# attention1 of a four-layer network in one pass: 8-bit probabilities of two heads per transposing DMA, converted by GpSimd

## The chip, the cores and the metric

One core of one Trainium2 chip runs the whole network in one launch. The metric is the device time of an execution in microseconds; smaller is better. The core has TensorE (PE; PEld are its weight loads), VectorE (DVE), ScalarE (ACT), GpSimd (POOL) and SyncE (SP), which here issues DMAs only.

## What is computed

Four layers, each an attention and a feed-forward part, on x of 1024 tokens (16 x 64) by 256. The change touches only the attention of layer 1:

```python
q  = layernorm(x) @ Wq + bq           # 16 heads of 16, fake-quantised per token and head (127 levels)
k, v = ctx @ Wkv + bkv                # fake-quantised, laid out in the prologue
p  = softmax(q @ k.T / 4)             # each token attends to all 1024 context tokens
p  = fake_quant_unsigned(p)           # round(p / s) * s, s = max(p) / 255
x  = x + (p @ v) @ Wp + bp
```

The largest probability of a row becomes 255: exp(s - max + ln 255), rounded to an integer, is the quantised probability up to a factor, which the division by the sum takes out.

## The kernel before, in words

x stays in SBUF as 8 tiles of 128 tokens by 256. Most stages work on half of it, four tiles, at a time. `program` (L2137) calls each stage twice, once for a half, in the order attention0, ffn0, attention1, ffn1, and so on. Each stage is a block in which every engine has a queue of its own, written by hand, and waits on semaphores that count; a block ends when all its engines have ended.

In `attention1` (L778) a **unit** is one head of one tile: 64 units in a half, 16 in a tile, tile by tile. Before the units stand the layer norm of the four tiles, their transposes by TensorE, the query product and its bias (L985), and the quantising of the first tile's queries (L992 to L1000). The integer queries are laid three times in 48 rows, since keys stand in three parts that add up, and are turned by TensorE (`turn_q`, L896, through bank 7; ScalarE copies them out, L947). For each unit:

- TensorE: scores of 128 tokens by 1024 context tokens (`scores`, L875), into two of six PSUM banks. The three double banks (NS = 3) form a ring, and unit u waits for the exponential of unit u - 3.
- DVE: the largest score of each row (L1007). GpSimd: from it the exponential's bias, one value per row (L860).
- ScalarE: the exponential with its sum, as int16 (L965). DVE: a cast to bf16 two units later (L1013, BACK = 2).
- SP: a DMA that transposes the 128 x 1024 probabilities (L850). TensorE: eight products with the values, weights the transposed probabilities, 16 columns each, into a part of bank 6 (`values`, L885), LAG = 6 units behind the scores.

All these queues are in order, and the work of whole tiles is written between units by the unit's number h in the tile: `scale_out` (L1017, L1020; h = 5), `turn_out` (L905; 7), `quantised` of the next tile (8), `project` (L912; 9), `add` (L1026; 11) and `turn_q` of the next tile (12). ScalarE's copies belong to them (L947, L953). A function named with j - 1 finishes the tile before. NA = 6 buffers hold biases, probabilities and transposed probabilities.

`Norm` (L74 on; L90, L93, L95, L98 on DVE, L103 on ScalarE) is the layer norm that every stage uses. In attention3 the rows below show GpSimd instructions at L1625, L1629 and L1638.

## Time and profile before

| | us |
|---|---|
| median of 3 runs (1236.8 to 1239.74) | 1238.0 |
| the profiled execution, its own time | 1239.74 |
| its span, first to last instruction | 1237.9 |
| DVE busy in the span | 815.4 (66%) |
| PE busy | 915.5 (74%) |
| ACT busy | 522.4 (42%) |
| POOL busy | 68.8 (6%) |
| attention1, both halves | 272.7 of the span, from 212.96 to 485.63 |

The shares are averages over stages that have different limits, so they don't tell what attention1 waits for. In rows of a timeline the first number is the start in us, the second the time from the first start to the last end of the merged instructions, and the brackets hold the idle time of the engine just before and what ended it. The mean granted clock of TensorE is 0.749 over the span, where 1.00 is 2.4 GHz.

### The profile page before, as it was taken

To read this page: it belongs to the slowest core of one execution; us is meant where nothing else is said; L and a number is where in the kernel's file an instruction comes from. 1 tells how busy PE (TensorE), PEld (TensorE's weight loads), DVE (VectorE), ACT (ScalarE), POOL (GpSimd) and SP (SyncE) were. 2 spreads that over 40 slices of the span, in tenths; PEclk is the share of its full clock that TensorE was granted. 3 is DMA by queue.
4 is the path that set the end of the run, shared out by engine and by line. 5 is a ranking of instruction groups with operands and counts; after the bars stand their busy time and mean duration, and the time that the engine had idled before them with its cause. 6 is when DMAs were issued, how large, how long until landed. Compare 5 with 4: busy or idle time off the path is not lost. (4 is left out here: it accounts for less than half of the span.)

```text
span 1237.9 us, 15644 instructions
## 1 busy us (share of the span) xinstructions
PE 915.5 (74%) x5735; PEld 601.8 (49%) x5735; DVE 815.4 (66%) x1398; ACT 522.4 (42%) x764; POOL 68.8 (6%) x169
## 2 busy tenths in 40 slices
PE   5357865688858884737447999928981899699997
PEld 3246632233232331424336888704540454578886
DVE  5896555899859986676755444465626571477876
ACT  2665323578737773323313443323332244233332
POOL 0000000122202220000000000020002000000000
PEclk9567667655565555767657999958995799589999
DMA  9240000388918884000000000080007100111101
GB/s 326 111 106 1 2 1 1 65 154 151 162 30 156 154 154 69 1 1 1 1 0 1 1 1 1 1 145 11 1 1 131 25 1 1 52 39 52 52 26 35
DMA packets 174252, 68.72 MB, mean 56 GB/s; under 512 B 143072, under 2 KB 169824, under 8 KB 174176
## 3 DMA queue, kind: packets, MB, share of 16 engines
q1 hardware_dynamic: 173760, 67.58, 26.1%
q8 instruction: 46, 0.75, 0.2%
q10 hardware_dynamic: 416, 0.13, 0.1%
q14 instruction: 30, 0.25, 0.1%
HBM read 26.67 MB, written 7.41 MB: 28 GB/s over the span
## 5 line engine op out<-in xcount | busy, mean ns | idle before, releaser
L965 ACT ACTIVATE a_probs_int<-banks,a_bias,a_qscale 128x1024 int16<-128x1024 f32 x128 | 154.0, 1204 | 48.3 <-POOL a_bias L860 48.3
L1007 DVE TENSOR_REDUCE a_top<-banks 128x1 f32<-128x1024 f32 x128 | 155.4, 1216 | 12.6 <-PE banks L875 12.6
L875 PE MATMUL banks<-kT,a_qT 48*128 48x512 bf16 x256 | 127.9, 606 | 29.4 <-ACT a_probs_int L965 16.4
L1722 PE MATMUL banks<-a_e,a_values 128*72 128x256 f32 x512 | 126.9, 392 | 2.2 <-ACT a_out L1764 1.7
L1775 ACT ACTIVATE a_e<-banks 128x1024 f32<-128x1024 f32 x64 | 65.3, 1023 | 127.7 <-PE banks L1701 127.7
L1824 DVE TENSOR_REDUCE a_negtop<-banks 128x4 bf16<-128x1024 f32 x64 | 76.1, 1218 | 55.6 <-PE banks L1690 55.2
L885 PEld LDWEIGHTS banks<-v,a_probsT 128*128 128x128 bf16 x1024 | 37.4, 106 | 114.1 <-DMA a_probsT<-a_probs 67.3
L1722 PEld LDWEIGHTS banks<-a_e,a_values 128*72 128x72 f32 x512 | 69.5, 145 | 45.6 <-issue 16.6
L1690 PE MATMUL banks<-a_kop,a_qop 48*128 48x256 bf16 x256 | 31.1, 336 | 54.0 <-DMA a_qop<-q_parts_dram 43.9
L885 PE MATMUL banks<-v,a_probsT 128*128 128x16 bf16 x1024 | 49.0, 177 | 15.3 <-DMA a_probsT<-a_probs 15.0
L1538 DVE TENSOR_TENSOR f_hidden<-f_gelu,banks 128x512 f32<-128x512 f32 x32 | 22.0, 688 | 55.4 <-ACT f_gelu L1508 55.4
L860 POOL TENSOR_SCALAR a_bias<-a_top,a_qneg 128x1 f32<-128x1 f32 x128 | 46.9, 367 | 200.2 <-DVE a_top L1007 189.8
L1799 DVE RECIPROCAL a_inv<-a_out 8x512 f32<-8x512 f32 x8 | 26.8, 3344 | 46.8 <-ACT a_out L1764 46.7
L2056 DVE SCALAR_TENSOR_TENSOR x<-banks,f_comb,x 128x256 f32<-128x256 f32 x128 | 55.5, 476 | 0.2 <-PE banks L1950 0.2
L1925 PE MATMUL banks<-f_xT_high,f_w_high 128*128 128x512 f32 x136 | 54.7, 402 | 0.4 <-ACT f_score L1972 0.4
L1013 DVE CAST a_probs<-a_probs_int 128x1024 bf16<-128x1024 int16 x128 | 53.2, 415 | 2.1 <-ACT a_probs_int L965 2.1
L1925 PE MATMUL banks<-f_xT_low,f_w_high 128*128 128x512 f32 x136 | 54.4, 400 | 0.0
L1925 PE MATMUL banks<-f_xT_high,f_w_low 128*128 128x512 f32 x136 | 53.9, 396 | 0.0
L1462 PE MATMUL banks<-f_xT_high,f_w_high 128*128 128x512 f32 x128 | 51.4, 401 | 1.2 <-DVE f_xT_low L1531 1.2
L1462 PE MATMUL banks<-f_xT_low,f_w_high 128*128 128x512 f32 x128 | 51.1, 399 | 0.0
L1462 PE MATMUL banks<-f_xT_high,f_w_low 128*128 128x512 f32 x128 | 50.8, 397 | 0.0
L1690 PEld LDWEIGHTS banks<-a_kop,a_qop 48*128 48x128 bf16 x256 | 9.4, 103 | 79.3 <-issue 59.0
(298 smaller groups left out, 1917.5 us busy)
## 6 DMA issues: line engine op xcount, KB each, us to landing
f_w_raw<-in_L_ffn_experts_gate_up SPq DMA_DIRECT2D x16, 256.0 KB, 2.7
k_parts_dram<-c_parts SPq DMA_DIRECT2D x1, 3072.0 KB, 9.3
a_kop<-k_parts_dram SPq DMA_DIRECT2D x4, 768.0 KB, 10.9
w2T<-in_L_ffn_w_gating SPq DMA_DIRECT2D x2, 1024.0 KB, 10.0
a_probsT<-a_probs SPq DMA_TRANSPOSE x128, 3.4
f_w_raw<-in_L_ffn_experts_down SPq DMA_DIRECT2D x16, 128.0 KB, 2.6
q_parts_dram<-a_parts SPq DMA_DIRECT2D x4, 384.0 KB, 4.9
a_qop<-q_parts_dram SPq DMA_DIRECT2D x8, 192.0 KB, 3.5
```

The source lines that it names most:

```text
L860: nc.gpsimd.tensor_scalar(bias[:, u % NA:u % NA + 1], top[:, u % NA:u % NA + 1], q_neg[:, j, h:h + 1], LN255, ALU.mult, ALU.add).then_inc( ...
L875: mm = nc.tensor.matmul(bank[2 * scores_at(u) + c][:, :], qT[rows, h // 2, j * P:(j + 1) * P], m.kT[rows, h // 2, c * 512:(c + 1) * 512], ...
L885: mm = nc.tensor.matmul(bank[6][:, h * N1:(h + 1) * N1], aT[:, u % NA, c, :], m.v1[:, c, h * N1:(h + 1) * N1], start=(c == 0), stop=(c == ...
L965: nc.scalar.activation(a_int[:, u % NA, :], m.two_banks[scores_at(u)][:, :], ACT.Exp, bias=bias[:, u % NA:u % NA + 1], scale=q_scale[:, j, ...
L1007: nc.vector.tensor_reduce(top[:, u % NA:u % NA + 1], m.two_banks[scores_at(u)][:, :], X, ALU.max).then_inc(s_top, 1)
L1013: nc.vector.tensor_copy(a[:, u % NA, :], a_int[:, u % NA, :]).then_inc(s_a, 1)
L1462: mm = nc.tensor.matmul(bank[2 * gu + n % 2][:, :], left, right, start=(i == 0), stop=(i == len(ops) - 1))
L1722: mm = nc.tensor.matmul(bank[6][0:VC, s * D:(s + 1) * D], values_of[:, j % 2, c, s, h * VC:(h + 1) * VC], e[:, u % NE, e_, c, :], start=(h ...
L1775: nc.scalar.activation(e[:, u % NE, :, :, :].rearrange("p e c n -> p (e c n)"), m.two_banks[place["exp", u]][:, :], ACT.Exp, scale=N3 ** - ...
L1824: nc.vector.tensor_reduce(neg[:, u, :], m.two_banks[n % NB][:, :].rearrange("p (i n) -> p i n", n=D), X, ALU.max, negate=True).then_inc(s_ ...
L1925: mm = nc.tensor.matmul(bank[2 * gu + n % 2][:, :], left, right, start=(i == 0), stop=(i == len(ops) - 1))
L2056: ins = nc.vector.scalar_tensor_tensor(m.x_all[:, t, :], out, comb[:, t, expert - 1:expert], m.x_all[:, t, :], ALU.mult, ALU.add)
```

## The change

attention1 runs once, over 128 units of all eight tiles. ScalarE writes the probabilities as unsigned bytes, two heads interleaved in one int16 buffer, so that one DMA transposes a pair. GpSimd converts the transposed bytes of a pair to bf16 in the order in which they lie, and TensorE takes one head's weights from it with a stride of two elements. DVE no longer casts; it computes the bias (GpSimd did) right behind the largest score. GpSimd also lays the quantised queries a second and third time (DVE did). Both biases, of the queries and of the output, are products of one row on TensorE (they were additions on DVE). Turning x, the query product and the quantising of the next tile stand between the units of each tile. Turning the queries goes through a double bank of the ring. LAG is 10, and the tile work has other places. Semaphores are shared with ffn1, without a barrier in between.

```diff
-    def vector(self, nc, dve, x):
+    def vector_stats(self, nc, dve, x):
...
+    def vector_rstd(self, nc, dve):
         dve.wait_ge(self.s_std, 1)
         nc.vector.reciprocal(self.rstd[:, :], self.std[:, :]).then_inc(self.s_rstd, 1)
         dve.wait_ge(self.s_rstd, 1)
+    def vector_xn(self, nc, x, j):
+        nc.vector.tensor_scalar(self.xn[:, j, :], x[:, j, :], self.moments[:, j, 0:1],
+                                self.rstd[:, j:j + 1], ALU.subtract, ALU.mult).then_inc(self.s_xn, 1)
+    def vector(self, nc, dve, x):
+        self.vector_stats(nc, dve, x)
+        self.vector_rstd(nc, dve)
...
-def attention1(nc, sems, m, bank, half):
+def attention1(nc, sems, m, bank):
     NS = 3
-    NA = 6
-    BACK = 2
+    NA = 4
+    NV = 3
+    NB = 6
+    LAG = 10
+    NU = NT * H1
+    APPLY, TURN_X, PROJECT_Q, QUANTISE, REPEAT_Q = 0, 1, 3, 5, 2
+    SCALE_OUT, TURN_OUT, PROJECT, TURN_Q, ADD = 10, 12, 13, 13, 15
+    products = [("q", 0)]
+    for u in range(NU):
+        products.append(("s", u))
+        if u % H1 == TURN_Q and u // H1 + 1 < NT:
+            products.append(("q", u // H1 + 1))
+    place = {p: n % NS for n, p in enumerate(products)}
...
+        two = sb("a1_probs_pair", [P, NA, T], I16)
+        twoT = sb("a1_probs_pairT", [P, NA, NT, P], I16)
+        aT = sb("a1_probsT", [P, NV, NT, P, 2], BF16)
...
         with nc.Block() as block:
             @block.sync
             def _(sp):
-                for u in range(NU):
-                    sp.wait_ge(s_a, u + 1)
-                    if u >= NA:
-                        sp.wait_ge(s_o, u - NA + 1)
-                    sp.dma_start_transpose(aT[:, u % NA, :, :], a[:, u % NA, :]).then_inc(s_aT[u % NA], 16)
+                for k in range(NU // 2):
+                    sp.wait_ge(s_exp, 2 * k + 2)
+                    if k >= NA:
+                        sp.wait_ge(s_a, k - NA + 1)
+                    sp.dma_start_transpose(twoT[:, k % NA, :, :], two[:, k % NA, :]).then_inc(s_twoT[k % NA], 16)
             @block.gpsimd
             def _(pool):
+                def repeat_q(n):
+                    pool.wait_ge(s_qr, n + 1)
+                    nc.gpsimd.tensor_scalar(q_scale[:, n, :], q_scale4[:, n, :], 0.25, 1.0, ALU.mult, ALU.mult).then_inc(s_qs, 1)
+                    for i in range(1, 3):
+                        nc.gpsimd.tensor_copy(q_int[:, n % 2, :, i * N1:(i + 1) * N1], q_int[:, n % 2, :, 0:N1]).then_inc(s_qi, 1)
                 nc.gpsimd.memset(q_int[:, :, :, 3 * N1:QROWS], 0.0).then_inc(s_zero, 1)
-                for u, (h, j) in enumerate(units):
-                    pool.wait_ge(s_top, u + 1)
-                    if u >= NA:
-                        pool.wait_ge(s_exp, u - NA + 1)
-                    nc.gpsimd.tensor_scalar(bias[:, u % NA:u % NA + 1], top[:, u % NA:u % NA + 1], q_neg[:, j, h:h + 1], LN255,
-                                            ALU.mult, ALU.add).then_inc(s_bias, 1)
+                repeat_q(0)
+                for k in range(NU // 2):
+                    j, h = 2 * k // H1, 2 * k % H1
+                    pool.wait_ge(s_twoT[k % NA], 16 * (k // NA + 1))
+                    if k >= NV:
+                        pool.wait_ge(s_o, 2 * (k - NV) + 2)
+                    nc.gpsimd.tensor_copy(aT[:, k % NV, :, :, :].rearrange("p c q two -> p (c q two)"),
+                                          twoT[:, k % NA, :, :].rearrange("p c q -> p (c q)").bitcast(U8)).then_inc(s_a, 1)
+                    if h == REPEAT_Q and j + 1 < NT:
+                        repeat_q(j + 1)
             @block.tensor
             def _(pe):
...
+                def free_banks(n):
+                    if n >= NS:
+                        kind, i = products[n - NS]
+                        pe.wait_ge({"q": s_qT_sb, "s": s_exp}[kind], i + 1)
+                def scores(n, u):
+                    h, j = u % H1, u // H1
                     rows = slice(h % 2 * QROWS, h % 2 * QROWS + 3 * N1)
+                    free_banks(n)
                     if h == 0:
                         pe.wait_ge(s_qT_sb, j + 1)
...
                     for c in range(2):
...
+                        mm = nc.tensor.matmul(bank[2 * (n % NS) + c][:, :], qT[rows, j % 2, h // 2, :],
                                               m.kT[rows, h // 2, c * 512:(c + 1) * 512], start=True, stop=True)
                     mm.then_inc(s_s, 1)
                 def values(u):
-                    h, j = units[u]
-                    pe.wait_ge(s_aT[u % NA], 16 * (u // NA + 1))
+                    h, j = u % H1, u // H1
+                    pe.wait_ge(s_a, u // 2 + 1)
                     if h == 0 and j:
                         pe.wait_ge(s_on, j)
+                    at = h * N1
                     for c in range(NT):
-                        mm = nc.tensor.matmul(bank[6][:, h * N1:(h + 1) * N1],
-                                              aT[:, u % NA, c, :], m.v1[:, c, h * N1:(h + 1) * N1],
-                                              start=(c == 0), stop=(c == NT - 1))
+                        mm = nc.tensor.matmul(bank[6][:, at:at + N1], aT[:, u // 2 % NV, c, :, u % 2],
+                                              m.v1[:, c, h * N1:(h + 1) * N1], start=(c == 0), stop=(c == NT - 1))
                     mm.then_inc(s_o, 1)
...
+                def turn_x(n):
+                    pe.wait_ge(norms[n // HT].s_xn, n % HT + 1)
+                    if n >= 3:
+                        pe.wait_ge(s_x, n - 2)
+                    for k in range(KD):
+                        mm = nc.tensor.transpose(left[:, k * P:(k + 1) * P], norms[n // HT].xn[:, n % HT, k * P:(k + 1) * P], m.ident[:, :])
+                    mm.then_inc(s_x_in, 1)
+                def project_q(n):
+                    pe.wait_ge(s_xT_sb, n + 1)
+                    nc.tensor.matmul(right, m.ones[0:1, :], m.bq1[0:1, :], start=True, stop=False)
+                    for k in range(KD):
+                        mm = nc.tensor.matmul(right, xT[:, n % 2, k, :], m.w1q[:, k, :], start=False, stop=(k == KD - 1))
+                    mm.then_inc(s_q, 1)
+                def turn_q(n, tile):
+                    free_banks(n)
+                    pe.wait_ge(s_zero, 1)
+                    pe.wait_ge(s_qi, 2 * (tile + 1))
                     for p in range(H1 // 2):
...
+                        mm = nc.tensor.transpose(bank[2 * (n % NS)][:, :].bitcast(BF16)[:, p * P:(p + 1) * P],
+                                                 q_int[:, tile % 2, 2 * p:2 * p + 2, :].rearrange("p h r -> p (h r)"), m.identb[:, :])
                     mm.then_inc(s_qT, 1)
                 def turn_out(j):
                     pe.wait_ge(s_on, j + 1)
...
+                    pe.wait_ge(s_qm, min(j + 3, NT))
                     for k in range(KD):
...
+                        mm = nc.tensor.transpose(left[:, k * P:(k + 1) * P], o[:, j % 2, k * P:(k + 1) * P], m.ident[:, :])
                     mm.then_inc(s_oT, 1)
                 def project(j):
                     pe.wait_ge(s_oT_sb, KD * (j + 1))
+                    nc.tensor.matmul(right, m.ones[0:1, :], m.bp1[0:1, :], start=True, stop=False)
                     for k in range(KD):
...
+                        mm = nc.tensor.matmul(right, oT[:, j % 2, k, :], m.w1p[:, k, :], start=False, stop=(k == KD - 1))
                     mm.then_inc(s_proj, 1)
...
+                turn_x(0)
+                project_q(0)
+                for n, (kind, i) in enumerate(products):
+                    if kind == "q":
+                        turn_q(n, i)
+                    else:
+                        scores(n, i)
+                        if i >= LAG:
+                            values(i - LAG)
+                        j, h = i // H1, i % H1
+                        if h == TURN_X and j + 1 < NT:
+                            turn_x(j + 1)
+                        if h == PROJECT_Q and j + 1 < NT:
+                            project_q(j + 1)
                         if h == TURN_OUT and j:
                             turn_out(j - 1)
                         if h == PROJECT and j:
                             project(j - 1)
...
+                for u in range(NU - LAG, NU):
+                    values(u)
+                turn_out(NT - 1)
+                project(NT - 1)
...
+                nc.scalar.activation(root[:, :], m.eps[:, 0:1], ACT.Sqrt)
+                for half in range(HALVES):
+                    norms[half].scalar(nc, act, m.eps)
+                x_copy(0)
                 q_copy(0)
...
+                for u in range(NU):
+                    j, h = u // H1, u % H1
+                    k = u // 2
                     act.wait_ge(s_bias, u + 1)
...
+                    if k >= NA:
+                        act.wait_ge(s_twoT[k % NA], 16 * (k // NA))
+                    nc.scalar.activation(two[:, k % NA, :].bitcast(U8).rearrange("p (n two) -> p n two", two=2)[:, :, u % 2],
+                                         m.two_banks[place["s", u]][:, :], ACT.Exp, bias=bias[:, u % NB:u % NB + 1],
                                          scale=q_scale[:, j, h:h + 1], accum_out=den[:, j, h:h + 1]).then_inc(s_exp, 1)
+                    if h == TURN_X and j + 1 < NT:
+                        x_copy(j + 1)
                     if h == TURN_OUT and j:
                         out_copy(j - 1)
...
+                    if h == TURN_Q and j + 1 < NT:
                         q_copy(j + 1)
...
+                def quantised(n):
+                    q = right.rearrange("p (h n) -> p h n", n=N1)
+                    qs = qf[:, :].rearrange("p (h n) -> p h n", n=N1)
+                    dve.wait_ge(s_q, n + 1)
+                    link(nc.vector.tensor_reduce(q_max[:, n, :], q, X, ALU.max, apply_absolute_value=True))
+                    link(nc.vector.tensor_scalar(q_scale4[:, n, :], q_max[:, n, :], 1.0 / 127.0, 4e-8, ALU.mult, ALU.max))
+                    link(nc.vector.reciprocal(q_inv[:, n, :], q_scale4[:, n, :]))
+                    if n:
+                        dve.wait_ge(s_qr, n)
+                    nc.vector.tensor_tensor(qs, q, q_inv[:, n, :].unsqueeze(2).broadcast_to([P, H1, N1]), ALU.mult).then_inc(s_qm, 1)
+                    dve.wait_ge(s_qm, n + 1)
+                    if n >= 2:
+                        dve.wait_ge(s_qT, n - 1)
+                    nc.vector.tensor_scalar(q_int[:, n % 2, :, 0:N1], qs, ROUND, ROUND, ALU.add, ALU.subtract).then_inc(s_qr, 1)
                 def top_of(u):
+                    h, j = u % H1, u // H1
+                    at = slice(u % NB, u % NB + 1)
                     dve.wait_ge(s_s, u + 1)
-                    if u >= NA:
-                        dve.wait_ge(s_bias, u - NA + 1)
-                    nc.vector.tensor_reduce(top[:, u % NA:u % NA + 1], m.two_banks[scores_at(u)][:, :], X, ALU.max).then_inc(s_top, 1)
-                def to_bf16(u):
-                    dve.wait_ge(s_exp, u + 1)
-                    if u >= NA:
-                        dve.wait_ge(s_aT[u % NA], 16 * (u // NA))
-                    nc.vector.tensor_copy(a[:, u % NA, :], a_int[:, u % NA, :]).then_inc(s_a, 1)
+                    if h == 0:
+                        dve.wait_ge(s_qs, j + 1)
+                    nc.vector.tensor_reduce(top[:, at], m.two_banks[place["s", u]][:, :], X, ALU.max, negate=True).then_inc(s_top, 1)
+                    dve.wait_ge(s_top, u + 1)
+                    if u >= NB:
+                        dve.wait_ge(s_exp, u - NB + 1)
+                    nc.vector.tensor_scalar(bias[:, at], top[:, at], q_scale[:, j, h:h + 1], LN255, ALU.mult, ALU.add).then_inc(s_bias, 1)
...
+                def apply(n):
+                    half = n // HT
+                    norms[half].vector_xn(nc, m.x_all[:, half * HT:(half + 1) * HT, :], n % HT)
+                for half in range(HALVES):
+                    norms[half].vector_stats(nc, dve, m.x_all[:, half * HT:(half + 1) * HT, :])
+                    if half == 0:
+                        norms[0].vector_rstd(nc, dve)
+                        apply(0)
+                norms[1].vector_rstd(nc, dve)
                 quantised(0)
...
+                for u in range(NU):
                     j, h = u // H1, u % H1
...
+                    if h == APPLY and j + 1 < NT:
+                        apply(j + 1)
+                    if h == QUANTISE and j + 1 < NT:
+                        quantised(j + 1)
+                    if h == SCALE_OUT and j:
+                        scale_out(j - 1)
+                    if h == ADD and j:
+                        add(j - 1)
+                    top_of(u)
+                scale_out(NT - 1)
+                add(NT - 1)
...
-                for stage in (attention1, ffn1):
-                    sems = Sems(nc)
-                    for half in range(HALVES):
-                        m.take_half(half)
-                        stage(nc, sems.of_half(half), m, bank, half)
-                    sems.close()
+                sems = Sems(nc)
+                attention1(nc, sems, m, bank)
+                for half in range(HALVES):
+                    m.take_half(half)
+                    ffn1(nc, sems.of_half(half), m, bank, half)
+                sems.close()
```

## Rows read from the trace of the kernel before

**Rows 1.** Windows of attention1; columns: us, then busy us of each engine, PEclk, DMA share, GB/s

```profile
212.96:227.99 15.03, 9.00 (x37) 6.76 (x38) 9.37 (x31) 3.85 (x5) 0.95 (x1) 0.67 0.00 0
227.99:337.12 109.13, 91.27 (x638) 31.27 (x636) 103.07 (x162) 85.09 (x135) 23.10 (x63) 0.51 0.84 145
337.12:363.63 26.51, 14.11 (x83) 9.98 (x84) 11.57 (x38) 6.10 (x11) 1.32 (x2) 0.58 0.21 41
363.63:472.60 108.97, 90.77 (x630) 30.99 (x628) 103.07 (x162) 85.10 (x135) 23.10 (x63) 0.51 0.82 144
472.60:485.63 13.03, 5.05 (x54) 3.21 (x54) 2.19 (x7) 2.25 (x7) 0.37 (x1) 0.50 0.50 95
```

**Rows 2.** Timeline, one unit in the steady part

```profile
244.99 1.20 ACT L965 ACTIVATE a_probs_int<-banks,a_bias,a_qscale 128x1024 int16<-128x1024 f32 x1 [0.17 <-POOL a_bias L860]
...
246.21 1.21 DVE L1007 TENSOR_REDUCE a_top<-banks 128x1 f32<-128x1024 f32 x1
...
246.34 1.03 PE L875 MATMUL banks<-kT,a_qT 48*128 48x512 bf16 x2
...
247.68 1.21 DVE L1007 TENSOR_REDUCE a_top<-banks 128x1 f32<-128x1024 f32 x1
...
247.92 1.20 ACT L965 ACTIVATE a_probs_int<-banks,a_bias,a_qscale 128x1024 int16<-128x1024 f32 x1 [0.17 <-POOL a_bias L860]
```

**Rows 3.** Timeline, scores where nothing holds them

```profile
250.64 1.03 PE L875 MATMUL banks<-kT,a_qT 48*128 48x512 bf16 x2
...
251.92 1.03 PE L875 MATMUL banks<-kT,a_qT 48*128 48x512 bf16 x2
```

**Rows 4.** Timeline, a projection and what follows; a turning of queries

```profile
325.16 2.07 PE L912 MATMUL banks<-w1p,a_xT 128*128 128x256 f32 x4 [0.63 <-ACT a_xT L953]
...
327.17 1.03 PE L875 MATMUL banks<-kT,a_qT 48*128 48x512 bf16 x2
...
328.24 1.22 DVE L1007 TENSOR_REDUCE a_top<-banks 128x1 f32<-128x1024 f32 x1 [2.17 <-PE banks L875]
...
410.74 1.01 PE L896 MATMUL banks<-identb,a_qint 128*128 128x128 bf16 x8
```

**Rows 5.** Timeline of DVE in ffn1, a chain of small instructions

```profile
513.04 1.22 DVE L1262 TENSOR_REDUCE f_hmax<-f_y 128x1 f32<-128x1024 f32 x1
514.30 0.15 DVE L1263 TENSOR_SCALAR f_hmax<-f_hmax 128x1 f32<-128x1 f32 x1
...
514.68 0.21 DVE L1265 TENSOR_SCALAR f_dscale<-f_hmax,w_scale 128x1 f32<-128x1 f32 x1
514.81 0.14 DVE L1266 TENSOR_SCALAR f_hinv<-f_hinv 128x1 f32<-128x1 f32 x1
```

**Rows 6.** The page's DMA issues, us from issue to landing

```profile
a_probsT<-a_probs SPq DMA_TRANSPOSE x128, 3.4
```

**Rows 7.** Copies by POOL: timeline, then durations in ns of L1638, min/median/max

```profile
805.72 0.23 POOL L1625 COPY a_spread<-ident 8x64 f32<-8x64 f32 x1
...
L1638 POOL COPY a_values<-ctxT x16: 289/293/377, 810.8 to 1012.5; 128x128 f32<-128x128 f32 x16
```

**Rows 8.** Timeline of POOL and DVE at the start of attention3

```profile
806.01 4.42 POOL L1629 MEMSET a_values<- 128x5184 f32 x1
...
807.58 0.18 DVE L95 RECIPROCAL a_ln_rstd<-a_ln_std 128x4 f32<-128x4 f32 x1 [0.36 <-ACT a_ln_std L103]
...
807.80 3.75 DVE L98 TENSOR_SCALAR a_xn<-x,a_ln_moments,a_ln_rstd 128x256 f32<-128x256 f32 x4
```

**Rows 9.** Weight loads: the last unit of a half; durations in ns of L885

```profile
343.41 0.29 PEld L885 LDWEIGHTS banks<-v,a_probsT 128*128 128x128 bf16 x8 [0.94 <-DMA a_probsT<-a_probs]
...
L885 PEld LDWEIGHTS banks<-v,a_probsT x1024: 102/104/118, 236.1 to 479.8; 128*128 128x128 bf16 x171
```

**Rows 10.** Windows, columns as in rows 1, where PE is busy throughout

```profile
358.00:360.00 2.00, 2.00 (x8) 1.65 (x7) 1.64 (x7) 0.00 (x0) 0.00 (x0) 0.66 0.00 0
382.00:388.00 6.00, 6.00 (x48) 2.34 (x48) 5.67 (x8) 4.98 (x7) 1.20 (x5) 0.50 0.90 169
```

164 lines of the change are left out of this document (39 added, 125 removed).

## The prediction

> **What bounds the kernel now.** I read the page first: its shares of busy time are averages over a dozen stages and say little here. Then the windows of the one stage that changes, attention1: 272.7 of the span's 1237.9 us, of it 109.1 and 109.0 us between the first reduction's start and the last one's end in either half, and 54.6 of starts and ends [rows 1]. Then its timeline. A unit is one head of one tile of 128 tokens; its reductions start 1.47 us apart [rows 2]. DVE does a reduction and a cast per unit, is busy for 103.1 of 109.1 us and sets the pace. ScalarE (1.20 a unit) fits below it. TensorE barely does: where nothing holds it, scores follow scores after 1.28 us [rows 3], some 0.96 of scores and 0.3 of eight value products, at a granted clock of 0.51, nearly all of it at 1.2 GHz [rows 1]. The third thing to see is the ring of three double banks. Scores start 1.35 us after the start of the exponential that frees their bank, the reduction 1.07 later at the earliest, the next exponential 1.71 after that: 4.13 us for three units against 3 x 1.47 = 4.41 [rows 2, 4]. So DVE holds only 0.28 us of finished scores in reserve, and whatever TensorE does between scores can starve it: a projection (a wait of 0.63, then 2.0 us) leaves DVE idle for 2.17 us [rows 4]. That is the last tile's; in others the quantising of the next queries stands beside the block, and a tile is 109.1 / 4 = 27.3 us, 3.8 over 16 x 1.47, mostly DVE's own extra work.
>
> **What the change does, part by part.** Sums are against the profiled execution, 1239.74 us (span 1237.9 and 1.84 around it), which is 1.74 above the median of 1238.0. Some 0.2% is what a measurement of this kernel can tell from no change.
>
> *DVE per unit.* The cast goes; the bias comes over from POOL, behind a wait on the reduction. Such a chain: reduction 1.22, next instruction 0.04 after its end, a 128x1 tensor-scalar with a scalar from a tile 0.21, the instruction behind it 0.13 after its start [rows 5]. 1.22 + 0.04 + 0.13 = 1.39 us, 0.08 less; I take that (bounds: 1.30 were the bias free, 1.47 with its 0.21 whole). The ring: 1.35 + 1.07 + (1.22 + 0.04 + 0.21 + 0.05) = 3.94, below 3 x 1.39, with 0.23 us in reserve. What is late next is therefore anything that TensorE does between scores.
>
> *The transposes by DMA.* Half as many, same size. The DMA share is 0.84 [rows 1] and one lands in 3.4 us [rows 6], but nothing on the path waits for them except at an end. Worth nothing inside.
>
> *GpSimd's conversion.* 2048 elements a pair. Copies: 64 elements 0.23 us, 128 elements 0.293 by the median and 0.377 at the longest [rows 7]. By the median 0.23 + 1984 x 0.97 ns = 2.15 us; above, by the longest, 0.23 + 1984 x 2.28 ns = 4.75; below, by a memset of 5184 in 4.42 [rows 8], 1.75. I take 2.15, as the copy is the same operation. Values of a pair are due 6 units after its second exponential, 9.3 us; transpose 3.4, conversion 2.15 and 0.3 of hand-overs are 5.9. Hidden, with 8 x 2.15 and 1.1 of query copies in a tile of over 30 us.
>
> *Weights with a stride of two.* No row has one. Contiguous ones take 0.29 for eight, though each lasts 0.104 [rows 9]; did they no longer overlap, +0.54 us a unit is the upper bound; nothing is the lower. I take nothing: the columns are as many. ScalarE's stride of two bytes in the output: nothing, with 1.20 below 1.39; even 0.2 more would leave the ring at 4.1.
>
> *The blocks on TensorE, and here is the cost.* At 1.2 GHz a product 128x256 f32 takes 1.0 us (two in 2.0 [rows 4]). The biases become products of one row of f32, 256 columns too: between nothing and 1.0; I take 1.0, as scores with 48 rows of 128 take no less than 0.48 for 512 columns of half the width [rows 3]. A projection is 3.0, a query product 3.0, turning the queries 0.95 [rows 4], turning a tile of f32 0.67. Query work moves from the start into every tile. DVE's own extra work: scale 0.6, add 0.33, normalise 0.3, quantise 0.46 + 0.21 + 0.29 + 0.46 + 0.21 = 1.6, each from the start of such an instruction to the next one's in the same timeline.
> Take the reduction of unit 10 as time 0. Exponential 12 starts at 2 x 1.39 + 1.52 = 4.3 and ends at 5.5; the two copies of the turned output end at 6.1; the projection, in order behind values 3, waits for them, ends at 9.15, the queries' turning at 10.1, and only then come scores 14, reduced from 11.2. Unhindered that would be 5.6: **5.6 us lost**. In the next tile the copy of the turned x follows exponential 1; the query product waits for it and ends 3.0 us late: **3.0 us lost**, and quantising stands behind it, not beside it. A middle tile: 16 x 1.39 = 22.2, + 0.6 + 5.6 + 0.33 + 0.3 + 3.0 + 1.6 = 33.7 us. It is 27.3 now. The first tile lacks scale, add and projection (turning costs 0.65) and the last lacks all query work: 27.8 each. 6 x 33.7 + 55.6 = 257.8.
>
> *DVE and GpSimd.* Normalise instructions (f32, 128x256) begun at 807.80, inside a memset of 4.42 us on POOL, took 3.75 for four: the first ended with the memset, the others took 0.37 each after it. A reciprocal of 4 elements inside the same memset took 0.18 [rows 8]. So such an instruction waits until POOL's ends. In the new loop normalise and rounding do: POOL holds 2.15 of some 4.2 us, mean wait 1.1, so 0.55 each, 14 of them, 7.7 us (0 to 14 x 2.15 = 30).
>
> *Start and end.* Start: x copied at 4.95 after the block's start (now 4.91: the second half's statistics stand ahead), product 3.0, quantise 1.7, GpSimd 1.1, turn 0.95, copy and scores 2.1 + 1.1, with hand-overs 14.5 us; now 15.0, twice [rows 1]. End: 11.5 and 13.0 now from the last reduction's end, the second with 0.8 more for the barrier that goes. The bias saves 0.2, the cast 0.4, the queue of transposes 0.9 (the last of four lands 1.2 to 1.4 after the one before it, so values start at 343.41 [rows 9]); the conversion adds 2.25, a pair's values 0.35, the bias row 1.0: 13.6, and 0.2 to the next block, 13.8. The one pass saves 54.6 - 28.3 = 26.3.
>
> **Sum:** 14.5 + 257.8 + 7.7 + 13.8 = 293.8 for 272.7: +21.1. 1239.7 + 21.1 - 1.7 = 1259 on the scale of the median.
>
> **Rivals.**
> *The clock rises (faster).* Place: the blocks. For: PE would be busy almost without a gap from the projection to unit 3 of the next tile, and in a start the clock went to 1.00 (2.4 GHz) at about 359 after some 4.5 us of f32 products (0.66 over 358 to 360) [rows 10]. Against: 382 to 388, PE busy 6.00 of 6 us with a turning of queries inside, stayed at 0.50 [rows 10]. At 2.4 GHz the first loss is 3.2 and the second 1.05: tiles 29.3, ends 25.4 and 25.8, 6 x 29.3 + 51.2 + 26.3 + 7.7 = 261: -11.7, 1226; without the port waits 1219. It decides once the losses shrink by 2.6 us a tile.
> The Trainium skill (TensorE: Matmul & The Clock Gate, Part 1) says that throttled is the default and sustained activity releases it; by that rule alone the denser loop would give this rival's time, and 382 to 388 does not agree with it.
> *The bias waits for GpSimd.* It is the same opcode as the normalise, f32 from and to SBUF. If one element waits too, each copy meets at least one bias for 2.15 - 1.39 = 0.76 to 2.15, mean 1.45; two of eight copies fall into DVE's idle stretches; 6 x 1.45 = 8.7 a tile, of which some 3.7 come back as a slower DVE has more scores in reserve: 8 x 5 = 40 more, 1299. Against: small instructions ran beside the memset (the reciprocal), but none is a tensor-scalar.
> The Trainium skill (Vector Engine (DVE) Microarchitecture Reference, section 5.1) gives tensor-scalar a mode that uses both read ports when the outermost count is even or odd and equal on both sides; one element fits its words, so by it this rival holds. No row here has that shape beside GpSimd.
> *Conversion or weights at their upper bounds.* 4.75 a pair makes a tile of 39, +42 more: 1300 and above. Weights +0.54: 16 x 1.82 + 8.2 of blocks = 37.3 a tile, +29: 1288.
> *It does little.* Pairing removes transfers that were not waited for; if the other terms cancel, no change.
>
> **Chances.** Forecast 0.35; bias waits 0.24; clock, or losses that I oversize, 0.30; upper bounds 0.07; no net change 0.04. Faster 0.30, same 0.04, slower 0.66. The forecast's own range is 1245 to 1275; the whole, reaching below the clock's 1226 and up to the bias's 1299, from 1217 to 1303, leaves out under 2 in 10.
>
> **What would show it.** Right: two gaps in DVE's reductions per tile, before unit 14 (some 5 us) and before unit 4 (some 3 us), both released by TensorE; 1.39 us between other reductions; conversions of about 2.1 us, not waited for; granted clock 0.50. Wrong: clock 1.00 in the loop; bias instructions longer than 0.3 us or gaps ahead of them; conversions over 4 us or values waiting for POOL; weight loads over 0.29 per eight.

## The result

1275.6 us (median of four runs, 1271.7 to 1277.5) against 1238.3 (four runs): 3.0% slower, ratio 1.0297, 95% interval 1.0269 to 1.0325. The forecast was 1259, slower, in a range of 1217 to 1303. The profiled execution is the quickest of the four, 1271.69 us with a span of 1269.9; part of what makes it quick lies ahead of the stage (below), and the other three have no trace.

### The profile page after: what moved, and what is told of

It is laid out like the page before. It is cut to its first block and busy times, and to the rows that moved or that the text cites. A ratio compares the mean times of both kernels' runs of the same rounds, so it can differ in the third digit from the quotient of the medians.

```text
span 1269.9 us, 15346 instructions
## 1 busy us (share of the span) xinstructions
PE 935.2 (74%) x5767; PEld 608.8 (48%) x5767; DVE 808.3 (64%) x1348; ACT 522.4 (41%) x769; POOL 148.9 (12%) x128
## 5 line engine op out<-in xcount | busy, mean ns | idle before, releaser
L1053 DVE TENSOR_REDUCE a_top<-banks 128x1 f32<-128x1024 f32 x128 | 155.6, 1216 | 65.5 <-PE banks L900 64.6
L1009 ACT ACTIVATE a_probs_pair<-banks,a_bias,a_qscale 128x1024 uint8<-128x1024 f32 x128 | 154.6, 1208 | 88.4 <-DVE a_bias L1057 83.5
L880 POOL CAST a_probsT<-a_probs_pairT 128x2048 bf16<-128x2048 uint8 x64 | 121.3, 1896 | 161.8 <-PE banks L911 108.1
L1869 DVE TENSOR_REDUCE a_negtop<-banks 128x4 bf16<-128x1024 f32 x64 | 76.0, 1218 | 54.6 <-PE banks L1735 54.3
L1970 PE MATMUL banks<-f_xT_high,f_w_high 128*128 128x512 f32 x136 | 54.6, 402 | 0.4 <-ACT f_score L2017 0.4
L1735 PEld LDWEIGHTS banks<-a_kop,a_qop 48*128 48x128 bf16 x256 | 9.4, 104 | 79.6 <-issue 59.3
L2023 ACT ACTIVATE f_silu<-banks 128x512 f32<-128x512 f32 x34 | 20.4, 599 | 64.7 <-PE banks L1970 64.7
## 6 DMA issues: line engine op xcount, KB each, us to landing
a_kop<-k_parts_dram SPq DMA_DIRECT2D x4, 768.0 KB, 10.9
```

Source lines behind the costliest of these rows:

```text
L880: nc.gpsimd.tensor_copy(aT[:, k % NV, :, :, :].rearrange("p c q two -> p (c q two)"), twoT[:, k % NA, :, :].rearrange("p c q -> p (c q)"). ...
L1009: nc.scalar.activation(two[:, k % NA, :].bitcast(U8).rearrange("p (n two) -> p n two", two=2)[:, :, u % 2], m.two_banks[place["s", u]][:, ...
L1053: nc.vector.tensor_reduce(top[:, at], m.two_banks[place["s", u]][:, :], X, ALU.max, negate=True).then_inc(s_top, 1)
L1869: nc.vector.tensor_reduce(neg[:, u, :], m.two_banks[n % NB][:, :].rearrange("p (i n) -> p i n", n=D), X, ALU.max, negate=True).then_inc(s_ ...
L1970: mm = nc.tensor.matmul(bank[2 * gu + n % 2][:, :], left, right, start=(i == 0), stop=(i == len(ops) - 1))
```

## The profile after

First the windows of attention1: start to the first reduction, the reductions, the rest, and one tile. The columns are those of [rows 1].

```profile
206.52:221.18 14.66, 5.99 (x21) 2.98 (x22) 6.13 (x26) 4.46 (x7) 1.50 (x4) 0.50 0.00 0
221.18:502.81 281.63, 221.20 (x1396) 84.38 (x1396) 214.53 (x317) 175.69 (x283) 123.06 (x83) 0.50 0.33 60
502.81:516.00 13.19, 5.70 (x56) 3.48 (x56) 1.31 (x4) 1.92 (x5) 4.39 (x3) 0.50 0.11 21
296.15:333.75 37.60, 29.27 (x188) 11.45 (x187) 28.12 (x41) 22.31 (x36) 16.05 (x11) 0.50 0.29 57
```

The stage takes 309.5 us where it took 272.7 [rows 1]: +36.8. Starts and ends are 27.9 where they were 54.6, so the one pass saves 26.7, and the DMA share falls from 0.84 to 0.33; but the reductions stretch from 218.1 to 281.6. DVE is busy for 28.1 us of a tile of 37.6. The rest of the program accounts for what is missing to the span's +32.0: it is 1.6 us longer behind the stage and 6.4 shorter ahead of it, where no line that runs has changed. Over one step there the granted clock was 1.00 in this execution and 0.50 in that of before, which is 2.6 of the 6.4 us (5.27 us now, the first row, and 7.85 then, the second):

```profile
122.17:127.44 5.27, 2.52 (x100) 2.30 (x93) 2.87 (x4) 0.19 (x1) 0.00 (x0) 1.00 0.01 3
```

```profile
123.55:131.40 7.85, 5.10 (x118) 4.61 (x114) 2.86 (x4) 0.19 (x1) 0.00 (x0) 0.50 0.01 2
```

In the profiles of the fourteen kernels attention1 starts between 206.5 and 213.0 us, though all have the same work ahead of it. So differences of single executions are read stage by stage here, and those of kernels by medians.

Now the page's groups (line, engine, instruction, count, then busy us and mean ns, then idle us ahead of it by what ended it):

```profile
L1053 DVE TENSOR_REDUCE a_top<-banks 128x1 f32<-128x1024 f32 x128 | 155.6, 1216 | 65.5 <-PE banks L900 64.6
L880 POOL CAST a_probsT<-a_probs_pairT 128x2048 bf16<-128x2048 uint8 x64 | 121.3, 1896 | 161.8 <-PE banks L911 108.1
L911 PEld LDWEIGHTS banks<-v,a_probsT 128*128 128x128 bf16 x1024 | 37.0, 106 | 112.9 <-issue 84.1
```

The reductions wait 64.6 us for scores. GpSimd's conversion takes 1.90 us a pair and waits 108 us for TensorE to free a buffer, so it is ahead of its user. A weight load with a stride of two lasts 106 ns.

Last the timeline of DVE and GpSimd from the query product to the end of quantising, the same in each of the middle tiles (other engines left out, but for the products):

```profile
291.58 1.21 DVE L1053 TENSOR_REDUCE a_top<-banks 128x1 f32<-128x1024 f32 x1
...
291.93 1.22 PE L927 MATMUL banks<-bq,ones 1*128 1x256 f32 x2 [0.29 <-ACT a_xT L985]
293.07 2.08 PE L929 MATMUL banks<-w1q,a_xT 128*128 128x256 f32 x4
295.08 1.03 PE L900 MATMUL banks<-kT,a_qT 48*128 48x512 bf16 x2
...
296.15 1.23 DVE L1053 TENSOR_REDUCE a_top<-banks 128x1 f32<-128x1024 f32 x1 [3.11 <-PE banks L900]
...
297.33 0.38 PE L911 MATMUL banks<-v,a_probsT 128*128 128x16 bf16 x8
297.41 0.21 DVE L1057 TENSOR_SCALAR a_bias<-a_top,a_qscale 128x1 f32<-128x1 f32 x1
297.54 0.41 DVE L1035 TENSOR_REDUCE a_qmax<-banks 128x16 f32<-128x256 f32 x1
...
297.85 1.90 POOL L880 CAST a_probsT<-a_probs_pairT 128x2048 bf16<-128x2048 uint8 x1 [4.18 <-PE banks L911]
297.99 1.78 DVE L1037 TENSOR_SCALAR a_qscale<-a_qmax 128x16 f32<-128x16 f32 x1
...
300.49 1.90 POOL L880 CAST a_probsT<-a_probs_pairT 128x2048 bf16<-128x2048 uint8 x1 [0.75 <-PE banks L911]
300.55 1.99 DVE L1045 TENSOR_SCALAR a_qint<-a_qf 128x256 bf16<-128x256 f32 x1
302.45 1.21 DVE L1053 TENSOR_REDUCE a_top<-banks 128x1 f32<-128x1024 f32 x1
```

There are two things to see. From reduction 3 (291.58) to reduction 4 (296.15) DVE waits 3.11 us for scores that stand behind the query product: 4.57 us instead of the 1.38 of a plain unit. Then quantising takes 4.91 us (297.54 to 302.45) where its instructions need 1.6: the scale lasts 1.78 us and the rounding 1.99, each to about the end of a conversion on GpSimd, while with GpSimd idle (the first tile's) they last 0.17 and 0.29:

```profile
215.54 0.17 DVE L1037 TENSOR_SCALAR a_qscale<-a_qmax 128x16 f32<-128x16 f32 x1
...
216.49 0.29 DVE L1045 TENSOR_SCALAR a_qint<-a_qf 128x256 bf16<-128x256 f32 x1
```

Products of a tile's own work that TensorE makes between two scores are called a block here. The query product above is one; the projection and the queries' turning are the other:

```profile
314.64 1.23 DVE L1053 TENSOR_REDUCE a_top<-banks 128x1 f32<-128x1024 f32 x1 [0.23 <-PE banks L900]
...
316.31 1.22 PE L953 MATMUL banks<-bp,ones 1*128 1x256 f32 x2 [1.40 <-ACT a_outT L995]
...
317.46 2.08 PE L955 MATMUL banks<-w1p,a_outT 128*128 128x256 f32 x4
...
319.33 1.06 PE L938 MATMUL banks<-identb,a_qint 128*128 128x128 bf16 x8
...
320.32 1.03 PE L900 MATMUL banks<-kT,a_qT 48*128 48x512 bf16 x2
...
321.39 1.23 DVE L1053 TENSOR_REDUCE a_top<-banks 128x1 f32<-128x1024 f32 x1 [5.28 <-PE banks L900]
```

From one reduction to the next 6.75 us instead of 1.38: 5.4 lost. A middle tile is 16 x 1.38 = 22.1, + 3.2 before unit 4, + 4.9 of quantising, + 0.6 of scaling, + 0.5 before units 11 to 13, + 5.4 before unit 14, + 0.3 of addition, + 0.6 of normalise (0.64 long instead of 0.41): 37.6.

## The experiments

Twelve kernels, each an edit of the changed one. Times are medians beside the kernel before on the same chip (1238.0 to 1239.1 each time); the changed kernel's 1275.6 was taken beside a 1238.3, so differences from it carry about 1 us more than their intervals. "Gap" is from the start of one reduction to that of the next. Single terms come first, then places, then GpSimd.

**Quantising reads PSUM.**

```diff
-                    qs = qf[:, :].rearrange("p (h n) -> p h n", n=N1)
+                    qs = q
+                    q_max = spare              # 16 columns of bank 7's left half
-                    pe.wait_ge(s_qm, min(j + 3, NT))
+                    pe.wait_ge(s_qr, min(j + 3, NT))
```

> Quantising without an operand that GpSimd could hold up: the maxima lie in PSUM, the scaled queries too, so the scale (128x16) and the rounding (128x256) read PSUM. Theory A, these two instructions wait for the end of GpSimd's conversion (1.78 for 0.17 us and 1.98 for 0.29 in the changed kernel) because both their ends are in SBUF: they fall to about 0.2 and 0.4 us, the middle tile of 37.6 us to 34.4, and the time by 1.3 + 1.6 + 5 x 3.3, less 8 x 0.1 for the slower rounding, 18.6 us: about 1257. Theory B, they are slow for another reason (a wait for TensorE or a semaphore that the profile puts into their duration): durations and time stay, 1276. Normalise instructions (0.64 for 0.41) are left as they are and stay in both.

1255.3 us (ratio to before 1.0123, 1.0096 to 1.0150). Theory A: 20.3 us, 18.6 expected.

```profile
295.75 1.89 POOL L881 CAST a_probsT<-a_probs_pairT 128x2048 bf16<-128x2048 uint8 x1 [4.18 <-PE banks L912]
295.90 0.17 DVE L1039 TENSOR_SCALAR a_qscale<-banks 128x16 f32<-128x16 f32 x1
...
296.87 0.42 DVE L1047 TENSOR_SCALAR a_qint<-banks 128x256 bf16<-128x256 f32 x1
```

Both have their full speed in all eight tiles, though the conversion runs beside them as before; a middle tile is 34.2 us. So these waits need source and destination in SBUF, and they are worth 20 of the 37 us.

**The bias over two elements.**

```diff
-                    nc.vector.tensor_scalar(bias[:, at], top[:, at], ...
+                    nc.vector.tensor_scalar(bias[:, both], top[:, both], ...
```

> The bias instruction takes two elements per partition instead of one (the second is a zero that nobody reads), else nothing changes. Theory A, it is one element per partition that exempts the bias from waiting for GpSimd: with two each conversion of 1.90 us holds up a bias by up to 1.9 us, some 1.0 us in the mean, for some 40 of the 64 conversions (the others fall into quantising or into DVE's idle stretches), of which the ring gives nothing back: 1300 to 1320 us. Theory B, small instructions of this kind never wait and the scale of 128x16 waits for its size or place: 1276, with the bias still at 0.21 us. The Trainium skill (Vector Engine (DVE) Microarchitecture Reference, section 5.1) says that two elements with one source in SBUF run in the mode with both read ports; by that sentence theory A holds.

1317.6 us (1.0626, 1.0595 to 1.0656), 42 more than the changed kernel. Durations in ns, min/median/max:

```profile
L1058 DVE TENSOR_SCALAR a_bias<-a_top,a_qscale x128: 228/228/1926, 227.6 to 551.7; 128x2 f32<-128x2 f32 x128
```

With one element the longest of 128 is 216 ns. One column more and it waits up to 1.9 us. This is the rival "the bias waits for GpSimd", with its forecast price of 40 us; what keeps the changed kernel clear of it is that a unit's bias is a single element. The Trainium skill (Vector Engine (DVE) Microarchitecture Reference, section 5.1) says that two elements from SBUF run with both read ports, and the wait at two elements fits that. Its condition for the mode (an outermost count even, or odd and equal) is put on the outermost dimension that isn't of size one. The prediction read one element as fitting these words; a single element has no such dimension, so the page leaves it open, and the runs show that it doesn't wait.

**Without the bias products** (the output lacks both biases).

```diff
-                    nc.tensor.matmul(right, m.ones[0:1, :], m.bq1[0:1, :], start=True, stop=False)
-                    nc.tensor.matmul(right, m.ones[0:1, :], m.bp1[0:1, :], start=True, stop=False)
```

> The two products of one row that add the biases are left out (the output lacks both biases). Theory A, a block between scores costs its whole length, as the ring has 0.2 us in reserve: each product has a duration of 1.15 to 1.22 us in the changed kernel, there are two in each of seven tiles and two at the ends, all on the path: 16 x 1.15 = 18.4 us, about 1257; gap before unit 4 3.4 instead of 4.57, before unit 14 5.6 instead of 6.75. Theory B, the blocks' lengths are hidden in part by the wait for ScalarE's copies or by DVE's quantising: less than half of it, above 1267.

1257.1 us (1.0137, 1.0108 to 1.0166): 18.5 less, 18.4 expected. Gaps 3.42 and 5.60 for 4.57 and 6.75. Each is paid in full.

**The projection one unit later.**

```diff
-    SCALE_OUT, TURN_OUT, PROJECT, TURN_Q, ADD = 10, 12, 13, 13, 15
+    SCALE_OUT, TURN_OUT, PROJECT, TURN_Q, ADD = 10, 12, 14, 13, 15
```

> The projection stands one unit later (after scores 14 instead of after scores 13), so that it no longer waits for ScalarE's copies and no longer stands in one block with the queries' turning. Theory A, of the 5.4 us lost before unit 14 some 1.4 are the wait for the copies (1.40 to 1.49 in the changed kernel) and the rest is the length of the products: the wait goes, the reserve of 0.2 counts twice, tiles are 1.4 to 1.7 us shorter, seven of them: 10 us less, about 1265. Theory B, ScalarE's copies come no earlier for the rest of the chain and DVE then waits for the projection at the addition before unit 15: 1274 or more.

1266.6 us (1.0210, 1.0188 to 1.0233): 9.0 less, tiles of 36.2. Gaps before units 14, 15 and 16 are 2.23, 4.43 and 2.38 for 6.75, 1.72 and 1.94 (the normalise then meets a conversion, 1.06). So about 1.4 of the 5.4 were the wait for ScalarE's copies, as my chain had it (the trace of the changed kernel has it as 1.40), and the remaining 4.0 are products. The edit also parts the block in two, so that the ring's 0.2 us count twice, and adds 0.4 at the normalise; the three weren't tried apart.

**Quantising one unit earlier.**

```diff
-    APPLY, TURN_X, PROJECT_Q, QUANTISE, REPEAT_Q = 0, 1, 3, 5, 2
+    APPLY, TURN_X, PROJECT_Q, QUANTISE, REPEAT_Q = 0, 1, 3, 4, 2
```

> One number of the changed kernel changes: DVE quantises the next queries before reduction 4 instead of before reduction 5. Theory A, the 3.2 us lost before unit 4 and the 4.9 us of quantising behind it are paid one after the other only because of the place: at 4, DVE begins to quantise as soon as the query product ends, while TensorE does scores 4, 5 and 6, and the ring is full again when it is done. The two gaps of 4.57 and 6.30 (10.9) become one of about 1.38 + 2.9 + 1.6 = 5.9 without waits for GpSimd, or up to 9.2 with all of them, and one of 1.38: tiles of 34.0 to 37.3, without a middle value that the rows give as the waits depend on where the conversions fall; I take 34, seven tiles less 3.6 each: 1250 (1250 to 1274). Theory B, TensorE's block holds up all behind it by its own length whatever DVE does beside it: no change, 1276.

1252.2 us (1.0104, 1.0088 to 1.0121): 23 us for one digit. Of DVE alone:

```profile
331.80 0.42 DVE L1035 TENSOR_REDUCE a_qmax<-banks 128x16 f32<-128x256 f32 x1 [2.14 <-PE banks L929]
332.25 0.17 DVE L1037 TENSOR_SCALAR a_qscale<-a_qmax 128x16 f32<-128x16 f32 x1
...
333.21 0.29 DVE L1045 TENSOR_SCALAR a_qint<-a_qf 128x256 bf16<-128x256 f32 x1
333.42 1.22 DVE L1053 TENSOR_REDUCE a_top<-banks 128x1 f32<-128x1024 f32 x1
```

The gaps of 4.57 and 6.30 become 5.23 and 1.38, 4.26 us less. Of these, 3.3 are the waits of scale and rounding, which are short in six of seven tiles; only the other 0.96 come from DVE quantising while TensorE makes scores 4 to 6. So of the 23 us about 17 are waits for GpSimd that no longer occur, and about 6 are work side by side.

The waits begin with the block. During it TensorE makes no value products, so no buffer comes free and GpSimd stands still (4.18 us in the timeline above). Behind it the value products of one head start at 296.05 and those of the pair's second head at 297.33; these release a conversion at 297.85, 1.7 us after reduction 4 begins. Quantising at 5 begins 1.4 us after it, so its scale comes 0.14 us behind the conversion. So the scale met a conversion in all seven tiles of the loop, and the rounding in five of them, and not by chance.

**Only the places.**

```diff
-    LAG = 10
+    LAG = 9
-    APPLY, TURN_X, PROJECT_Q, QUANTISE, REPEAT_Q = 0, 1, 3, 5, 2
-    SCALE_OUT, TURN_OUT, PROJECT, TURN_Q, ADD = 10, 12, 13, 13, 15
+    APPLY, TURN_X, PROJECT_Q, QUANTISE, REPEAT_Q = 0, 1, 9, 10, 4
+    SCALE_OUT, TURN_OUT, PROJECT, TURN_Q, ADD = 8, 11, 14, 14, 15
```

> The computation of the changed kernel with other places alone: query product after scores 9, quantising before reduction 10, scaling before 8, turning of the output after 11, projection and the queries' turning after 14, values nine units behind. Theory A, blocks cost their length less what DVE can do beside them, and waits for ScalarE's copies go: in a tile 16 x 1.38 = 22.1, scaling 0.6, the query product with quantising behind it 2.8 to 3.2 more than a unit, projection and turning together 3.15 + 0.95 - 0.2 = 3.9, addition 0.35, normalise 0.4 to 0.6: 30.1 to 31; waits for GpSimd add between nothing and 3.3: tiles of 30 to 34 instead of 37.6, 1222 to 1252, I take 1235. Theory B, the places only move the loss to other units: above 1265.

1227.5 us (0.9907, 0.9892 to 0.9922), where 1235 were expected, middle tiles of 29.3 to 31.0: with the computation of the changed kernel untouched it is 0.9% faster than before. Scale and rounding take 0.17 and 0.29 throughout; one normalise still waits (1.97 us for 0.41), in the tile of 31.0.

**Only the repairs**, at the old places: quantising from PSUM, the queries' bias added there by DVE, the projection's bias added to all of x in DVE's idle time at the start, behind all normalises, which move there too.

```diff
+                    link(nc.vector.tensor_tensor(right, right, m.bq1[:, :], ALU.add))
...
+                for n in range(1, NT):
+                    apply(n)
                 quantised(0)
+                for n in range(NT):
...
+                    link(nc.vector.tensor_tensor(m.x_all[:, n, :], m.x_all[:, n, :], m.bp1[:, :], ALU.add))
```

> The two repairs of the instructions without new places: quantising reads PSUM, the biases are added by DVE; the places and the distance of ten units are those of the changed kernel. Theory A, the terms add: 1275.6 - 20.3 (PSUM) - 18.4 (products, measured by leaving them out) + 7 x 0.46 (queries' bias on DVE, behind the query product) - 7 x 0.4 (normalises out of the loop): about 1237, the same as the kernel before within 0.3%. Theory B, they overlap, as the ring has other limits once both are gone: above 1245.

1238.2 us (1.0013, 0.9994 to 1.0033), 1237 expected: the terms add.

**Places and repairs together, and the same without PSUM.**

> Three repairs together: quantising reads PSUM (as in the first run of these), both biases are added by DVE (the projection's to all of x in DVE's idle time at the start, behind all normalises; the queries' in PSUM ahead of their maxima), and the places of the run before. Theory A: a tile is 22.1 + 0.6 of scaling + 0.35 of addition + product and quantising 2.3 more than a unit + projection and turning 2.65 more: 28.0, eight of them and starts and ends of 27 make 251 for 272.7 before and 309.5 in the changed kernel: 1276 - 58 = 1217, faster than the kernel before by 1.7%. Theory B, at such density something else binds (GpSimd's conversions are late for values nine units behind, or the granted clock falls below 0.50): 1235 or more, with values waiting for conversions in the trace.

> The fastest of these versions (1208.4) with quantising from SBUF as in the changed kernel: does its place alone keep it from GpSimd's conversions? Theory A, yes: at that place the conversions leave the port free (with the places alone the scale took 0.17 and the rounding 0.29 us in all eight tiles), and 1208 stays, less 8 x 0.13 for the faster rounding from SBUF: 1207. Theory B, the waits depend on where the conversions fall, and they fall elsewhere with tiles of 27.4 instead of 29.6: up to 7 x 3.3 = 23 us more, 1215 to 1231.

1208.4 us (0.9763, 0.9736 to 0.9789) and 1207.6 us (0.9766, 0.9739 to 0.9792): 2.4% faster than before, 68 us faster than the change as made. Windows of the first, the whole stage and one tile:

```profile
212.46:454.84 242.38, 205.78 (x1440) 81.09 (x1440) 208.22 (x362) 181.13 (x294) 128.25 (x89) 0.54 0.39 70
323.46:350.80 27.34, 25.34 (x181) 10.12 (x181) 24.64 (x42) 22.11 (x37) 15.92 (x12) 0.56 0.40 78
```

The tile is what it was before the change (27.3), so the second start and end that went are a gain: 242.4 us for 272.7. That is 9 us less than the 251 expected for the stage: a middle tile was reckoned at 28.0, and the shorter first and last ones as full. The granted clock is 0.56 in this tile as a mean of 0.50 and of some 3 us at 1.00. The gain doesn't hang on that: in the second kernel the clock is 0.50 over a stretch as long in which TensorE is busy for 26.65 of 26.84 us, and its time is the same.

```profile
326.03:352.87 26.84, 26.65 (x180) 10.28 (x180) 24.04 (x40) 21.68 (x35) 15.35 (x12) 0.50 0.41 79
```

At this place quantising needs no PSUM.

**GpSimd writes the pair apart** (contiguous weights).

```diff
-        aT = sb("a1_probsT", [P, NV, NT, P, 2], BF16)
+        aT = sb("a1_probsT", [P, NV, 2, NT, P], BF16)
-                    nc.gpsimd.tensor_copy(aT[:, k % NV, :, :, :].rearrange("p c q two -> p (c q two)"),
+                    nc.gpsimd.tensor_copy(aT[:, k % NV, :, :, :].rearrange("p two c q -> p (c q) two"),
```

> GpSimd writes the two heads of a pair apart, so that TensorE's weight loads are contiguous. Theory A, the stride of two costs TensorE nothing: loads stay at 0.106 us, the time differs only by what another duration of the conversion does to the waits of quantising (1276 if it stays at 1.90 us; each 0.1 us more adds 0.1 x 12 = 1.2). Theory B, the stride costs in scores or values that follow a load: the gaps of 1.38 stay (DVE sets them), but the losses before units 4 and 14 shrink, and 1265 or less results.

1623.2 us (1.3102, 1.3078 to 1.3125). Neither theory had this price:

```profile
L880 POOL CAST a_probsT<-a_probs_pairT 128x2048 bf16<-128x2048 uint8 x64 | 580.9, 9441 | 44.9 <-DMA a_probs_pairT<-a_probs_pair 44.9
L911 PEld LDWEIGHTS banks<-v,a_probsT 128*128 128x128 bf16 x1024 | 37.0, 106 | 310.3 <-POOL a_probsT L880 233.2
```

A conversion that reads the bytes in order and writes them in turn to the two heads' halves takes 9.44 us, five times 1.90. Whether that lies in runs of two elements or in the distance of 2 KB between writes wasn't parted, and one instruction for each head wasn't tried. GpSimd then bounds the loop (79.6 us a tile). The weight load stays at 106 ns, and eight in a row at 0.29 us, so no cost of the stride of two shows on TensorE, and "as it lies" is the part of the change that makes its conversion affordable. DVE's scale lasted 37.44 us there:

```profile
289.01 37.44 DVE L1037 TENSOR_SCALAR a_qscale<-a_qmax 128x16 f32<-128x16 f32 x1
```

**Four quarters a pair.**

```diff
+                    for part in range(4):
+                        c = slice(2 * part, 2 * part + 2)
-                    nc.gpsimd.tensor_copy(aT[:, k % NV, :, :, :]...
+                        ins = nc.gpsimd.tensor_copy(aT[:, k % NV, c, :, :]...
```

> GpSimd converts each pair in four instructions of 512 elements, one behind the other without a wait. With contiguous weights DVE's scale (128x16) waited 37.44 us, from 289.01 to the end of five conversions in a row at 326.42, not to the end of one. Theory A, that was chance and a waiting instruction gets its turn between two of GpSimd: with quarters (2048 in 1.90 us, so about 0.5) the waits of 1.61 and 1.69 fall to 0.3 to 0.5 and the time by 5 x 2.5 + 2.2 = about 15: 1262. Theory B, a waiting instruction of DVE gets no turn as long as GpSimd issues without a pause: the waits stay as long as a whole pair, 1276, somewhat more if four instructions take longer than 1.90 together.

1258.6 us (1.0177, 1.0153 to 1.0200), scale 0.50 and rounding 0.45 us in the middle tiles, quarters of 0.62:

```profile
299.51 2.34 POOL L882 CAST a_probsT<-a_probs_pairT 128x512 bf16<-128x512 uint8 x4 [3.79 <-PE banks L914]
299.66 0.50 DVE L1040 TENSOR_SCALAR a_qscale<-a_qmax 128x16 f32<-128x16 f32 x1
```

A waiting instruction gets its turn at the end of one of GpSimd's, though the next stands ready.

**Each conversion twice.**

```diff
+                    nc.gpsimd.tensor_copy(twice[:, k % 2, :], twoT[:, k % NA, :, :]...).then_inc(s_twice, 1)
                     nc.gpsimd.tensor_copy(aT[:, k % NV, :, :, :]...
```

> GpSimd makes each pair's conversion twice, one behind the other without a wait, the first time into a buffer that nobody reads: 3.8 us a pair. Two questions. Is the conversion itself hidden? Theory A, yes, GpSimd holds 8 x 3.8 + 1.0 = 31.4 of a tile of over 37.6 us, and with 3.4 of transposing a pair needs 7.2 us plus hand-overs of some 11 that there are; so no value product waits for long, and all that is added are DVE's waits. And those waits: if a waiting instruction gets its turn between two conversions in a row, as between quarters, the scale's wait stays under 1.9 us and the normalise, whose wait is 0.24 now, may meet one in full (up to 1.7 more a tile): 1276 to 1295. If it gets none while GpSimd goes on without a pause, as in the 37.44 us of the contiguous version, scale and rounding wait up to 3.7 us each: 3.6 to 4 more in each of seven tiles, 1301 to 1310. Theory B, the conversion is not hidden at 3.8: values wait for GpSimd, and the time is above 1320.

1278.6 us (1.0317, 1.0296 to 1.0339): 3 us more for twice the conversions, which the two intervals don't part from nothing. From the first reduction to the last it takes 279.0 us for 281.6, as the rounding waits 0.9 us instead of 1.7; the end of the stage, where nothing hides them, is 4.2 us longer. So in the loop conversions of 3.8 us a pair are hidden, and the waits end after one of them here too:

```profile
303.49 1.90 POOL L884 CAST a_twice<-a_probs_pairT 128x2048 bf16<-128x2048 uint8 x1 [1.21 <-issue]
303.65 1.77 DVE L1042 TENSOR_SCALAR a_qscale<-a_qmax 128x16 f32<-128x16 f32 x1
305.33 1.90 POOL L885 CAST a_probsT<-a_probs_pairT 128x2048 bf16<-128x2048 uint8 x1
```

Why the scale got no turn for 37.44 us where the conversions parted the heads stays open: there too they stood in a row, and only their length and their writes differed.

## Why the prediction was right, point by point

The sign, the place and the mechanism held: the one pass saves its starts and ends, and TensorE's blocks between scores cost more. The stage grew by 36.8 us where 21.1 were forecast, and 13.6 of the difference are one term; without that term it grew by 15.5 where 13.4 were forecast. 1275.6 lies in the whole range, but just outside the forecast's own, 1245 to 1275.

- *DVE per unit, 1.39.* Measured 1.38, reserve of the ring about 0.2. Right.
- *Loss before unit 14, 5.6.* Measured 5.4, and its parts by experiment: 1.15 of bias product, some 1.4 of wait for the copies, the rest projection and turning. Right.
- *Loss before unit 4, 3.0.* Measured 3.2, of it 1.15 the bias product. Right; bias products, taken at 1.0 each, are 1.15.
- *Quantising, 1.6 a tile and behind the product, not beside it.* Behind it, yes; one unit earlier, 0.96 of it is beside.
- *DVE and GpSimd, 7.7 us.* Here the forecast failed. From the durations: the scale 1.3 + 6 x 1.6 = 10.9, the rounding 5 x 1.7 = 8.5, normalise 0.65 + 5 x 0.23 = 1.8, together 21.3; the first two taken to PSUM gave 20.3 back. Two errors. I counted normalise and rounding and left out the scale, a tensor-scalar of the same kind (128x16), which waits 1.6 of its 1.78 us. And I took a mean wait, as if the two engines met by chance; they are released by the same event and meet in step. My bound of 30 held.
- *Conversion 2.15, hidden.* Measured 1.90, and hidden in the loop even at 3.8. (Six units of 1.39 are 8.3 us and not the 9.3 of the prediction; 5.9 is below either.) The upper bound of 4.75 wasn't run. It would make 39 us of GpSimd in a tile, as the prediction says, against the 37.6 measured; so from here it would cost some 11 us more by my estimate (8 x 1.4), where 42 above shorter tiles were priced.
- *Stride of two on TensorE and of two bytes on ScalarE, nothing.* 106 ns a load in either layout; the exponential 1.21 us for 1.20. Right.
- *Start 14.5, end 13.8.* 14.7 and 13.2. Right.
- *Rivals.* The clock stayed at 0.50 (1.2 GHz) through all of the stage, in its blocks too. The loop as a whole wasn't denser for TensorE, busy for 221.2 of 281.6 us (0.79) where it was 0.84 before [rows 1]; but from the projection on it was, as the prediction said, and the clock was 0.50 there:

```profile
316.31:327.39 11.08, 11.05 (x66) 4.93 (x66) 5.89 (x9) 5.59 (x8) 4.19 (x3) 0.50 0.21 41
```

The Trainium skill (TensorE: Matmul & The Clock Gate, Part 1) would by itself have had it rise in such a stretch; the trace does not agree. Why the clock rose in some stretches of other kernels and not here stays open. The bias doesn't wait, at one element; at two it costs 42. That the change does little: no.

In sum: 26.7 gained, 281.6 - 218.1 = 63.5 lost. Of these, 21 are DVE's waits for GpSimd; the rest is TensorE's blocks and what stood behind them, less the 0.09 us that each of 128 units gained. Other places alone brought back 48 (1275.6 to 1227.5), about 19 of them waits for GpSimd.

## What to carry to other kernels

In a ring with next to no reserve, place a side job of one engine directly at the wait that another's job makes. Here one unit later cost 23 us: about 6 because both were paid, and about 17 because the job then met GpSimd's next conversion. So after a move, look at what else has changed its time. Before giving GpSimd large work, list every DVE instruction of one source with both ends in SBUF and more than one element, and assume that those released by the same event meet in full, until a trace shows otherwise. When a merge saves starts and ends but moves work into the loop, the sum is decided by places, and the places should be tuned before the merge is judged: the same computation measured 3.0% slower and 0.9% faster.

## What the runs showed that I had not expected

- One element exempts a tensor-scalar from waiting for GpSimd (at most 216 ns in 128 cases), two don't (up to 1926 ns).
- GpSimd reads bytes and writes 2-byte elements at 1.90 us for 2048 in order, and at 9.44 us in pairs whose two writes lie 2 KB apart.
- Over the same unchanged step ahead of the stage, the granted clock was 0.50 in one execution and 1.00 in another, 2.6 us in that step; all that lies ahead of the stage differed by 6.4.
- TensorE busy for 26.65 of 26.84 us left the granted clock at 0.50.
